# A router's choice of the four largest of 16 experts: eight-largest instruction and running tie count in place of all-pairs comparison

### Which function is being tuned?

```python
x = hidden_states.reshape(-1, h)
logits = jnp.einsum('th,eh->te', x, gate_w)          # 16 experts
probs = jax.nn.softmax(logits, axis=-1)
topk_w, topk_idx = jax.lax.top_k(probs, TOP_K)       # TOP_K = 4
topk_w = topk_w / jnp.sum(topk_w, axis=-1, keepdims=True)
one_hot = (topk_idx[..., None] == jnp.arange(N_EXPERTS)).astype(topk_w.dtype)
scores = jnp.einsum('tk,tke->te', topk_w, one_hot)
g = jnp.einsum('th,ehi->tei', x, w1)
u = jnp.einsum('th,ehi->tei', x, w3)
act = jax.nn.silu(g) * u
expert_out = jnp.einsum('tei,eih->teh', act, w2)
out = jnp.einsum('teh,te->th', expert_out, scores)
```

### What does the change do?

The comparison of all pairs of experts (128 x 8 x 16 x 16 elements, five steps over them) goes, with its mask of lower indices. In its place the eight-largest instruction, once per tile of tokens, gives the sorted largest values, of which the fourth is the threshold. Experts above it are counted; experts equal to it get a running count in four doubling steps over a buffer that is padded with zeros; of these, those whose count together with the count above is at most four are chosen. GpSimd sets the two padded buffers to zero ahead of the router in place of making the mask.

```diff
         @part(pool_parts, "ln1f")
         def _(pool, b):
-            pool.memset(lower[:], 1.0).then_inc(lower_set, 1)
-            pool.wait_ge(lower_set, 1)
-
-            pool.affine_select(out=lower[:], in_=lower[:], compare_op=ALU.is_ge, fill=0.0, base=-1,
-                               pattern=[[1, EXPERTS], [-1, EXPERTS]], channel_multiplier=0).then_inc(lower_set, 1)
+            for t in ties:
+                pool.memset(t[:], 0.0).then_inc(ties_zero, 1)
...
             dve.wait_ge(r_exp, 1)
-            four = [P, TT, EXPERTS, EXPERTS]
-            mine = ex[:].unsqueeze(3).broadcast_to(four)
-            other = ex[:].unsqueeze(2).broadcast_to(four)
-            chain.step(dve.tensor_tensor(cmp_[:], other, mine, ALU.is_gt))
-            chain.settle()
-            chain.step(dve.tensor_reduce(rank[:], cmp_[:], AX.X, ALU.add))
-            chain.settle()
-            chain.step(dve.tensor_tensor(cmp_[:], other, mine, ALU.is_equal))
-            dve.wait_ge(lower_set, 2)
-            chain.settle()
-            chain.step(dve.tensor_tensor(cmp_[:], cmp_[:], lower[:].unsqueeze(1).broadcast_to(four), ALU.mult))
-            chain.settle()
-            chain.step(dve.tensor_reduce(rank2[:], cmp_[:], AX.X, ALU.add))
-            chain.settle()
-            chain.step(dve.tensor_tensor(rank[:], rank[:], rank2[:], ALU.add))
-            chain.settle()
-            chain.step(dve.scalar_tensor_tensor(SC[:], rank[:], float(TOP_K), ex[:], ALU.is_lt, ALU.mult))
+            all_ = [P, TT, EXPERTS]
+            for t in range(TT):
+                ins = dve.max(top8[:, t, :], ex[:, t, :])
+            chain.step(ins)
+            chain.settle()
+            fourth = top8[:, :, TOP_K - 1:TOP_K].broadcast_to(all_)
+            dve.wait_ge(ties_zero, 2)
+            chain.step(dve.tensor_tensor(equal[:], ex[:], fourth, ALU.is_equal))
+            chain.step(dve.tensor_tensor(above[:], ex[:], fourth, ALU.is_gt))
+            chain.settle()
+            chain.step(dve.tensor_copy(ties[0][:, :, PAD:], equal[:]))
+            chain.step(dve.tensor_reduce(n_above[:], above[:], AX.X, ALU.add))
+            chain.settle()
+            for n, step in enumerate((1, 2, 4, 8)):
+                from_, to = ties[n % 2], ties[(n + 1) % 2]
+                chain.step(dve.tensor_tensor(to[:, :, PAD:], from_[:, :, PAD:],
+                                             from_[:, :, PAD - step:PAD - step + EXPERTS], ALU.add))
+                chain.settle()
+            upto = ties[0][:, :, PAD:]
+            chain.step(dve.tensor_tensor(upto, upto, n_above[:].unsqueeze(2).broadcast_to(all_), ALU.add))
+            chain.settle()
+            chain.step(dve.scalar_tensor_tensor(equal[:], upto, float(TOP_K), equal[:], ALU.is_le, ALU.mult))
+            chain.settle()
+            chain.step(dve.tensor_tensor(above[:], above[:], equal[:], ALU.add))
+            chain.settle()
+            chain.step(dve.tensor_tensor(SC[:], above[:], ex[:], ALU.mult))
             chain.settle()
             chain.step(dve.tensor_reduce(selsum[:], SC[:], AX.X, ALU.add))
```

More of the change, by code:

```diff
@@ L2019, in flamingo_kernel @@
         ex = sb("router_exp", [P, TT, EXPERTS])
[L2020 to L2023, removed]
+        top8 = sb("router_top", [P, TT, 8])
+        above = sb("router_above", [P, TT, EXPERTS])
+        n_above = sb("router_above_count", [P, TT])
+        PAD = EXPERTS // 2
+        ties = [sb(f"router_ties{i}", [P, TT, PAD + EXPERTS]) for i in range(2)]
+        equal = sb("router_equal", [P, TT, EXPERTS])
         selsum = sb("router_selected_sum", [P, TT])
@@ L2039, in flamingo_kernel @@
         gw_split = signal("router_w_split")
-        lower_set = signal("router_lower_set")
+        ties_zero = signal("router_ties_zero")
         logits = signal("router_logits")
```

### What does the profiler show before the change?

One profiled execution on the slowest core, in us unless ns is written; L12 is line 12 of the kernel. 1 busy time (PEld: TensorE's weight loads), 2 busy tenths in 40 slices (PEclk: granted clock), 3 DMA queues, 4 the chain that ended last, 5 costly groups with the idle time before them and its releaser, 6 DMA issues.

```text
span 3002.0 us, 38642 instructions
## 1 busy us (share of the span) xinstructions
PE 2426.3 (81%) x14610; PEld 1717.0 (57%) x14610; DVE 1729.3 (58%) x2874; ACT 1057.7 (35%) x1602; POOL 1526.5 (51%) x904
## 2 busy tenths in 40 slices
PE   2865899698899999658758559987978999995685
PEld 1763555487555555358557445546865555553574
DVE  4467555556555555565636675546565555556566
ACT  1322344122344444344522224431223444443344
POOL 1422678321577888425135137872236788782340
PEclk9688999799899999879858789997989999997797
DMA  3000000200000000000220010002100000000020
GB/s 99 25 1 27 13 3 3 85 23 27 22 3 13 6 8 3 11 11 4 50 86 2 1 32 8 4 6 80 43 16 13 10 8 10 3 3 11 11 53 30
DMA packets 101268, 64.86 MB, mean 22 GB/s; under 512 B 21113, under 2 KB 100320, under 8 KB 100832
## 3 DMA queue, kind: packets, MB, share of 16 engines
q1 hardware_dynamic: 101088, 62.47, 7.5%
HBM read 60.36 MB, written 2.10 MB: 21 GB/s over the span
## 4 chain that ended last, share of the span: by engine, by line
PE 71%; DVE 17%; ACT 4%; issue 3%; POOL 2%; DMA 1%; SPq 1%; DVEq 0%; PEldq 0%; POOLq 0%; ACTq 0%
PE PA L1505 13%; PE PA L1490 7%; PE PB L1490 7%; PE PTV L230 5%; PE PTV L1455 4%; PE PTV L232 4%; PE PTV L231 4%; PE PA L230 4%; PE PA L231 3%; PE PA L232 3%; PE PB L230 3%; DVE neg_max_parts L1873 3%; PE PB L231 2%; PE PB L232 2%; DVE stats L294 2%
## 5 line engine op out<-in xcount | busy, mean ns | idle before, releaser
L1330 POOL TENSOR_TENSOR p_sum<-p_sum,p 128x1024 f32<-128x1024 f32 x280 | 666.2, 2379 | 145.2 <-ACT p L1795 127.4
L1873 DVE TENSOR_REDUCE neg_max_parts<-PTV 128x2 f32<-128x1024 f32 x368 | 451.2, 1226 | 415.0 <-PE PTV L1455 414.9
L1505 PE MATMUL PA<-p,v 128*64 128x512 f32 (+1 forms) x1728 | 422.0, 603 | 6.3 <-ACT o_raw L1776 6.3
L1795 ACT ACTIVATE p<-PA 128x1024 f32<-128x1024 f32 x192 | 197.1, 1027 | 478.2 <-PE PA L1490 474.6
L1505 PEld LDWEIGHTS PA<-p,v 128*64 128x64 f32 (+1 forms) x1728 | 107.2, 136 | 180.1 <-issue 131.6
L1455 PE MATMUL PTV<-k_hi,q_hi 64*128 64x512 f32 x736 | 170.9, 459 | 34.4 <-DVE neg_max_parts L1873 34.2
L1795 ACT ACTIVATE p<-PB 128x1024 f32<-128x1024 f32 x192 | 196.2, 1022 | 1.6 <-PE PB L1490 1.5
L1891 DVE RECIPROCAL inv_sums<-PB 128x256 f32<-128x256 f32 x88 | 150.6, 1734 | 29.1 <-PE PB L1512 29.1
L394 PE MATMUL PA<-ident,XN 128*128 128x128 f32 x168 | 43.0, 436 | 152.6 <-DVE XN L364 152.6
L1455 PEld LDWEIGHTS PTV<-k_hi,q_hi 64*128 64x128 f32 x736 | 70.6, 187 | 151.1 <-issue 95.0
L1330 POOL TENSOR_TENSOR p_sum<-p,p 128x1024 f32<-128x1024 f32 x48 | 113.9, 2372 | 63.4 <-ACT p L1795 63.4
(11 more groups left out here) (571 smaller groups left out, 7225.1 us busy)
## 6 DMA issues: line engine op xcount, KB each, us to landing
experts_raw<-in_L_ffn_w_dram SPq DMA_DIRECT2D x48, 256.0 KB, 4.1
experts_raw<-in_L_ffn_w_dram SPq DMA_DIRECT2D x12, 512.0 KB, 5.9
X<-in_x_dram SPq DMA_DIRECT2D x3, 1024.0 KB, 8.8
qk_raw<-in_L_xattn_Wq_dram SPq DMA_DIRECT2D x24, 128.0 KB, 2.2
prep_raw<-in_L_xattn_Wk_dram SPq DMA_DIRECT2D x16, 128.0 KB, 2.3
prep_raw<-in_L_xattn_Wv_dram SPq DMA_DIRECT2D x16, 128.0 KB, 2.4
prep_raw<-in_L_xattn_WqT_dram SPq DMA_DIRECT2D x16, 128.0 KB, 2.4
prep_raw<-in_L_xattn_Wo_dram SPq DMA_DIRECT2D x16, 128.0 KB, 2.4
```

Source lines behind the costliest of these rows:

```text
L1330: pool.tensor_tensor(PS[g % 2][:], first, PR[s % R][:], ALU.add).then_inc(add_p, 1)
L1505: ins = pe.matmul(OB[ROWS[hd], :], V[n // 2 % 2][0:kk, c, (n % 2) * P + hd * DH:(n % 2) * P + (hd + 1) * DH], PR[s % R][0:kk, hd, :], star ...
L1795: act.activation(PR[s % R][:], src, ACT.Exp).then_inc(ex, 1)
L1873: dve.tensor_reduce(NMX[g % 2][:, i % 2, :, i // 2], both, AX.X, ALU.max, negate=True).then_inc(m_red, 1)
```

### How fast was the old version?

| | before |
|---|---|
| median of 3 runs | 3003.48 us |
| the profiled execution's own time | 3003.77 us |
| span of the profiled execution | 3002.0 us |
| TensorE (PE) busy | 2426.3 us (81%) |
| VectorE (DVE) busy | 1729.3 us (58%) |
| ScalarE (ACT) busy | 1057.7 us (35%) |
| GpSimd (POOL) busy | 1526.5 us (51%) |
| chain of waits that ended last | PE 71%, DVE 17%, ACT 4%, issue 3% |
| mean granted TensorE clock | 0.892 |

### What was expected?

VectorE's router chain was taken to set the pace, with TensorE idle behind it. A gain of 8.3 us per pass, 16.7 in all, plus 0.5 us for TensorE's restart gave 2986.3 us, between 2982 and 2992.

### Faster or slower?

New time over old: 0.9964, so close to no change.

The changed kernel takes 2992.75 us (median of 7 runs, 2990.23 to 2995.91); the kernel before, beside it, 3005.16 us (median of 7, 3001.72 to 3006.25). The ratio is 0.9964, 95% interval [0.9953, 0.9976]: faster by 0.36%, some 12.4 us of the medians.

The account below looks back on a forecast made before the run.

Parts of the forecast that it names:

- the experts behind it move forward unchanged: Experts behind the router, both passes: they just move forward with the chain, 8.3 us per pass, 16.7 in all.
- VectorE waits for GpSimd in any case, so that wait stays: First router comparison on VectorE: reads its SBUF operands only after GpSimd's weight subtraction, ending at 575.74 and 2051.40 us.
- The eight maxima cost at most 2.6 us and hide under GpSimd's instruction: New router chain on VectorE: eight maxima, at most 2.6 us, fit under GpSimd's remaining 4.3 and 6.6 us.
- The rival, that they are held up too and 2.6 us per pass come back: Maxima on VectorE held up by GpSimd as well: 2.6 us a pass return, giving 2991 us; no separate chance given.
- The sign named for a slower kernel: Each maximum over 1.4 us behind GpSimd's end; at 2 us, some 15 us lost, 3018 us; chance of slower 0.02.
- expected gain of 8.3 us: Router, each pass: sum over the selected scores starts at 579.6 instead of 587.93, and 2055.2 instead of 2063.6.
- 3.8 us from GpSimd's end to the sum: Router chain on VectorE: two comparisons about 0.6 us, copy and count 0.6, eight dependent steps 2.6.
- A shorter idle of TensorE gives back a little, 0.5 us: TensorE's restart after idling, 0.78 us a matmul against 0.39: a shorter idle may return a little, counted as 0.5 us.

### Why the prediction had the cause of the gain right and the time missed its range

The main cause of the measured gain is the shorter chain of router steps on VectorE; what failed is the step that let the experts behind it move forward unchanged, for their steps grew from 4.61 to 4.67 us. TensorE stood idle until VectorE had the scores and the first activation, and from the start of GpSimd's weight subtraction to the sum over the selected scores the chain fell from 18.97 to 10.23 us in the first pass and from 18.98 to 10.21 in the second: 17.5 us. TensorE's restart came 8.73 us sooner in the first pass, counted from the same start, as the chain ended. Run by run this holds: with only the three wide steps for ties and the addition behind them taken out of the kernel before, the chain got 7.35 us shorter per pass and the kernel 14.0 us (95% interval 10.5 to 18.6); with the new router and the experts' weights where they lay modulo 64 bytes before, the kernel got 16.4 us shorter (12.3 to 20.7) in one comparison, where all the experts' buffers were moved, and 18.4 us (12.9 to 22.8) in another, where the weights alone were. A microsecond on this chain is a microsecond of the kernel, as closely as these intervals tell.

Point by point:

- *VectorE waits for GpSimd in any case, so that wait stays.* Right. The new first comparison ends 0.15 us behind GpSimd's instruction in either pass, as the old one, sixteen times as large, ended 2.14 us behind it. This is also why the chain could not fall to the sum of its own short steps: 6.63 us of "comparison" in the first pass is almost only this wait. The Trainium skill, page "SBUF — State Buffer", sections "Who interferes with whom" and "Summary: rules for kernel authors", says that a VectorE instruction with two inputs in SBUF contends with a GpSimd instruction that reads SBUF, and that the second to come blocks fully; the trace agrees, with these two instructions ending 0.15 us apart.
- *The eight maxima cost at most 2.6 us and hide under GpSimd's instruction.* Right: 0.71 us for eight, in the second pass from 2044.00 to 2044.71 while GpSimd's instruction ran from 2041.25 to 2048.01. The rival, that they are held up too and 2.6 us per pass come back, did not happen. The sign named for a slower kernel, over 1.4 us for each maximum behind GpSimd's end, doesn't follow from the sum: eight of them use up the expected gain of 8.3 us at 1.04 us each.
- *Then 3.8 us from GpSimd's end to the sum.* Nearly right. It took 578.32 - 574.87 = 3.45 us. Copy and count, and the two comparisons, each overlap a little. That is 0.4 us per pass to the good: 17.5 us in place of 16.7.
- *A shorter idle of TensorE gives back a little, 0.5 us.* Not seen. Its first large matmul after the wait takes 0.78 us after 13.28 us of idle time before, and also 0.78 us after 6.61 and after 4.19 us in the two passes of the changed kernel. All three restarts run at a granted clock of 0.50, which is 1.2 GHz, where the steady steps have 1.00.
- *"The experts behind it just move forward."* This is the step that failed. They moved forward and became slower: 4.67 us per step instead of 4.61, 3.1 us over four rounds, nearly all of a step's growth in the 512-column matmuls that stream the weights (2.80 us for twelve in place of 2.75). The change removed a buffer of 8,192 bytes per partition and some small ones, and the experts' buffers behind them slid down by 7,392 bytes, from multiples of 64 to 32 bytes past one. An unused 32 bytes put the steps back to 4.61 us and the kernel from 2992.74 to 2987.95 us; the same 32 bytes in the kernel before took its steps to 4.66 us and its time from 3004.34 to 3011.57 us. With the weights alone put back to multiples of 64 and the activations left 32 bytes past one, steps stood 4.62 us apart and the changed kernel took 2987.98 us, so it is the weights that matter.

The forecast was 2986.3 us, between 2982 and 2992, and the time was 2992.75. Of the 6.5 us between them, the place of the weights accounts for 4.8 us by the medians, a rough figure from five runs each; over all traces the rounds of experts differ by 3.6 us in the mean. With the place put right, the time was 2987.95 us, inside the range. Another 1.7 us are the base: the forecast was counted from 3003.48 us, the median of three runs, while the kernel before took 3005.16 us beside the changed one, and 3004.34 to 3006.36 in the other comparisons. The 0.5 us that did not come and the 0.8 us that the router gave beyond the sum nearly cancel. The range reached only 5.7 us above the forecast and had no term for anything that happens outside the instructions of the diff. What stays open is why 32 bytes past a multiple of 64 is dearer than a multiple of 64, and why the move by 32 bytes cost the kernel before 7.2 us, where its rounds of experts grew by 4.0.

### What carries over to other kernels?

Where one engine's chain of small dependent steps keeps TensorE idle, its length is the price, wait included: count from the end of the wait that both versions share, not from the chain's own start. A change that removes or adds a buffer also moves every buffer laid out behind it; before taking "the rest just moves forward" for granted, work out where the operands that TensorE streams will begin, and keep them where they were modulo 64 bytes with a few bytes of padding. When a part of a kernel that nobody touched changes its step by one per cent in every repetition, look at addresses as well as at the clock: here the steady steps ran at a granted clock of 1.00 in both kernels.

### What did the runs show of the hardware that was not expected?

**The place of a matmul's streamed operand has a price.** With 512 columns in the rounded 32-bit format, weights that begin 32 bytes past a multiple of 64 made twelve matmuls take 2.80 us in place of 2.75, some 4 ns each, with the old router as with the new one; the 256-column matmuls, whose weights moved as far, kept their time (twelve in 1.51 us in either kernel).

**Which of VectorE and GpSimd waits depends on who comes first, and not every VectorE instruction takes part.** In the second pass of the changed kernel with the experts' buffers put back to multiples of 64 bytes, two comparisons got in just ahead of GpSimd, and the copy behind them paid. VectorE:

```profile
2040.98 0.65 DVE L2095 TENSOR_TENSOR router_equal<-router_exp,router_top 128x128 f32<-128x128 f32 x1
2041.56 0.28 DVE L2096 TENSOR_TENSOR router_above<-router_exp,router_top 128x128 f32<-128x128 f32 x1
2041.87 6.68 DVE L2098 COPY router_ties<-router_equal 128x128 f32<-128x128 f32 x1
```

GpSimd:

```profile
2041.58 6.88 POOL L2203 TENSOR_TENSOR experts_lo<-experts_raw,experts_hi 128x3072 fp32r<-128x3072 f32 x1
```

The copy has a single input and 0.23 us of work, and shows 6.68. In the second pass of the kernel before with the experts' buffers moved by 32 bytes, the first wide comparison came ahead, and GpSimd's instruction took 8.67 us in place of 6.77. VectorE:

```profile
2048.82 2.42 DVE L2090 TENSOR_TENSOR router_compare<-router_exp 128x2048 f32<-128x2048 f32 x1 [0.38 <-ACT router_exp L2074]
2051.27 2.29 DVE L2092 TENSOR_REDUCE router_rank<-router_compare 128x128 f32<-128x2048 f32 x1
2053.59 6.42 DVE L2094 TENSOR_TENSOR router_compare<-router_exp 128x2048 f32<-128x2048 f32 x1
```

GpSimd:

```profile
2049.18 8.67 POOL L2193 TENSOR_TENSOR experts_lo<-experts_raw,experts_hi 128x3072 fp32r<-128x3072 f32 x1
```

The reduction in between kept its 2.29 us while GpSimd ran, and so did the eight maxima (0.71 us); the comparisons and the copy did not. In the Trainium skill, page "SBUF — State Buffer", section "Who interferes with whom", `tensor_reduce` never contends on this chip, a copy in its two-port mode does, and the order of issue decides who blocks; these rows agree, with 2.29 us for the reduction and 6.68 for the copy, though no row shows in which mode the copy ran.
